# A chain of eight sub-layers on one core: weights of six stages prepared inside the norm ahead of them, and DMA queues of the narrow attentions rearranged

## The edit

Each of the six stages becomes a generator. It first hands out two functions: `loads`, which SyncE runs in the norm's block, and `splits`, which VectorE runs there between its last square (or copy) and the eight products. Parts of the preparation that use TensorE stay in a block behind the norm. For l3f only the load moves. In l0a the k rows are loaded on ScalarE's queue, and sums, outputs and inverses on SyncE's. In l2a TensorE computes the far scores at the head of step 1 of each batch, and the output projection and the weighting of v come earlier in that step; its queues stay as they are. The diff, cut:

```diff
@@ -68,6 +68,10 @@
 
         with self.nc.Block() as block:
             yield block
+        self.clear()
+
+    def clear(self):
+
         numbers = sorted(s.num for s in self.sems)
         with self.nc.Block() as block:
             @block.gpsimd
...
+class Side:
+
+
+    def __init__(self, loads, splits):
+        self.loads, self.splits = loads, splits
+
+
+def beside(stage, norm):
+    norm(next(stage))
+    for _ in stage:
+        pass
+
+
+def layer_norm(nc, layer, c, src, dst, side, eps=0):
 
 
 
@@ -127,6 +118,10 @@
 
         def chunk(buf, n):
             return buf[:, n * TOKENS // CHUNKS:(n + 1) * TOKENS // CHUNKS]
+
+        @block.sync
+        def _(sp):
+            side.loads(sp)
 
         @block.tensor
         def _(pe):
...
@@ -167,13 +162,14 @@
                 hold(dve, sq_ready, n + 1)
                 nc.vector.tensor_scalar(tokens(dst, n), centred[s][:, :], 1.0, None, ALU.mult).then_inc(copied, 1)
             sweep(dve, SLOTS, 0, 1, UNITS // SLOTS, UNITS // SLOTS, step)
+            side.splits(dve)
             for n in range(CHUNKS):
                 dve.wait_ge(copied, (n + 1) * UNITS // CHUNKS)
                 dve.wait_ge(rstd_ready, n + 1)
                 nc.vector.tensor_tensor(chunk(dst, n), chunk(dst, n), chunk(rstd, n), ALU.mult)
 
 
-def unit_norm(nc, layer, c, src, dst, eps=0, out=None):
+def unit_norm(nc, layer, c, src, dst, side=None, eps=0, out=None):
 
     SLOTS, CHUNKS = 8, 8
     ON_ACT = (0, 1, 7, 12)
...
@@ -228,10 +224,17 @@
                 if n not in ON_ACT:
                     hold(dve, var_done, n - SLOTS + 1)
                     nc.vector.tensor_tensor(sq[n % SLOTS][:, :], tokens(src, n), tokens(src, n), ALU.mult).then_inc(dve_sq, 1)
+            if side is not None:
+                side.splits(dve)
             dve.wait_ge(act_sq, len(ON_ACT))
             for n in range(CHUNKS):
                 dve.wait_ge(rstd_ready, n + 1)
                 nc.vector.tensor_tensor(chunk(dst, n), chunk(src, n), chunk(rstd, n), ALU.mult).then_inc(normalised, 1)
+
+        if side is not None:
+            @block.sync
+            def _(sp):
+                side.loads(sp)
 
         if out is not None:
             @block.sync
...
@@ wide_attention: the block of its own before held the same lines @@
+            def loads(sp):
+                for dst, src in ((sq_[:, :, :], w["wq"].rearrange("p (h r) -> p h r", h=16)),
+                                 (sk_[:, :, :], w["wk"].rearrange("p (h r) -> p h r", h=16)),
+                                 (sv_[:, :], w["wv"])):
+                    sp.dma_start(dst, src).then_inc(loaded, 16)
+                sp.dma_start(so_[:, :, :], w["wo"]).then_inc(wo_loaded, 16)
+                sp.wait_ge(loaded, 48)
+                sp.wait_ge(wo_loaded, 16)
+
+            def splits(dve):
+                dve.wait_ge(loaded, 48)
+                n = 0
+                for stage, (high, low), scale in ((sq_[:, :, 0:D], wq, SCALE), (sk_[:, :, 0:D], wk, 1.0),
+                                                  (sv_[:, :].rearrange("p (h d) -> p h d", d=D), wv, 1.0)):
+                    high_v, low_v = (t[:, :].rearrange("p (h d) -> p h d", d=D) for t in (high, low))
+                    nc.vector.tensor_scalar(high_v, stage, scale, None, ALU.mult).then_inc(high_ready, 1)
+                    n += 1
+                    dve.wait_ge(high_ready, n)
+                    nc.vector.scalar_tensor_tensor(low_v, stage, scale, high_v.bitcast(FP32), ALU.mult, ALU.subtract)
+                dve.wait_ge(wo_loaded, 16)
+                centre_outputs(nc, dve, so_[:, :, :], wo_mean[:, :], centred, 0)
+                dve.wait_ge(centred, 3)
+                nc.vector.tensor_copy(wo[0][:, :, :], so_[:, :, :]).then_inc(high_ready, 1)
+                dve.wait_ge(high_ready, n + 1)
+                nc.vector.tensor_tensor(wo[1][:, :, :], so_[:, :, :], wo[0][:, :, :].bitcast(FP32), ALU.subtract)
+
+            yield Side(loads, splits)
+            ks.clear()
...
@@ gated_mlp @@
+            def loads(sp):
+                for dst, name in ((s12[:, :], "w12"), (sh[0][:, :], "h1"), (sh[1][:, :], "h2"), (scales[:, :], "scales")):
+                    sp.dma_start(dst, w[name]).then_inc(loaded, 16)
+                sp.dma_start(s3[:, :, :], w["w3"].rearrange("p (m o) -> p m o", m=4)).then_inc(loaded, 16)
+                sp.wait_ge(loaded, 80)
+
+            def splits(dve):
+                dve.wait_ge(loaded, 80)
+                n = 0
+                for stage, (high, low) in ((s12, w12), (sh[0], wh[0]), (sh[1], wh[1])):
+                    nc.vector.tensor_copy(high[:, :], stage[:, :]).then_inc(high_ready, 1)
+                    n += 1
+                    dve.wait_ge(high_ready, n)
+                    nc.vector.tensor_tensor(low[:, :], stage[:, :], high[:, :].bitcast(FP32), ALU.subtract)
+
+            yield Side(loads, splits)
+            b_scale = ks.bank("b_scale")
...
@@ chunked_attention @@
+            def splits(dve):
+                dve.wait_ge(wo_loaded, 16)
+                centre_outputs(nc, dve, wo[:, :, :], wo_mean[:, :], centred, 0)
+                dve.wait_ge(loaded, 16 * 7)
+                n = 0
+                for stage, (high, low) in ((rq, wq), (rk, wk)):
+                    nc.vector.tensor_scalar(high[:, :], stage[:, :], 1.0, None, ALU.mult).then_inc(high_ready, 1)
+                    n += 1
+                    dve.wait_ge(high_ready, n)
+                    nc.vector.tensor_tensor(low[:, :], stage[:, :], high[:, :].bitcast(FP32), ALU.subtract)
+                for h in range(H):
+                    nc.vector.tensor_copy(mask[:, h, :], rm[:, :])
+
+            yield Side(loads, splits)
+            b_turn, b_m = ks.bank("b_turn", 2), ks.bank("b_m", 2)
...
+                    dve.wait_ge(m_done, 1)
+                    nc.vector.tensor_scalar(wm[0][:, :], b_m[:, :], 1.0, None, ALU.mult).then_inc(high_ready, 1)
+                    dve.wait_ge(high_ready, 3)
+                    nc.vector.tensor_tensor(wm[1][:, :], b_m[:, :], wm[0][:, :].bitcast(FP32), ALU.subtract)
...
@@ -1745,10 +1770,10 @@
         if NC == 1:
             d_q, d_k = ([nc.dram_tensor(f"{layer}_d{n}{b}", (P, 3, SEQ), FP32, kind="Internal").ap() for b in range(2)]
                         for n in "qk")
-            STORES, LOADS = 4, HT + 1
+            STORES, LOADS, K_LOADS = 4, HT, 1
         else:
             d_qk = [nc.dram_tensor(f"{layer}_dqk{b}", (2, 2, NC * P, SEQ), FP32, kind="Internal").ap() for b in range(2)]
-            STORES, LOADS = 2, 3 * HT + 3
+            STORES, LOADS, K_LOADS = 2, 3 * HT, 3
         d_inv = [nc.dram_tensor(f"{layer}_dinv{b}", (P, 32), FP32, kind="Internal").ap() for b in range(2)]
 
         s_near = k.bank("s_near")
...
@@ -1821,6 +1846,7 @@
             def scores_near(n):
                 i, g = n // 4, n % 4
                 hold(pe, qk_loaded, 16 * LOADS * (i + 1))
+                hold(pe, k_loaded, 16 * K_LOADS * (i + 1))
                 hold(pe, near_top, n)
                 nc.tensor.matmul(s_near[:, :], c.ident_b[:, :], c.mask_q[:, :, :], start=True, stop=True,
                                  skip_group_check=True)
@@ -1912,18 +1938,24 @@
                 i, s, m = n // 4, n % 4, n - LAG
                 if live_quad(n) and s == 1:
                     scores_near(n)
+                if live_quad(n) and s == 1 and NC == 2:
+                    scores_far(n)
                 if live_quad(m):
                     scores_t(m, 0)
                 if live_quad(n) and s != 1:
                     scores_near(n)
                 if live_quad(m) and s != 1:
                     scores_t(m, 1)
-                if live_quad(n):
+                if live_quad(n) and (s != 1 or NC == 1):
                     scores_far(n)
+                if s == 1 and live_batch(i - 4) and NC == 2:
+                    project_out(i - 4)
                 if live_quad(m) and s == 1:
                     scores_t(m, 1)
-                if s == 1 and live_batch(i - 4):
+                if s == 1 and live_batch(i - 4) and NC == 1:
                     project_out(i - 4)
+                if live_quad(m - 1) and s == 1 and NC == 2:
+                    weigh_v(m - 1)
                 if live_quad(m):
                     scores_t(m, 2)
                 if s == 2 and live_batch(i + 2):
@@ -1931,7 +1963,7 @@
                         project_qk(i + 2, part)
                 if s == 3 and live_batch(i + 2):
                     project_v(i + 2)
-                if live_quad(m - 1):
+                if live_quad(m - 1) and (s != 1 or NC == 1):
                     weigh_v(m - 1)
                 if s == 3 and live_batch(i):
                     turn_tops(i)
@@ -1983,6 +2015,13 @@
                 hold(act, inv_loaded, 64 * (i - 1))
                 hold(act, inv_stored, 16 * i)
                 nc.scalar.dma_start(d_inv[i % 2], inv[i % 2][:, :]).then_inc(inv_stored, 16)
+
+            def load_k(j):
```

(180 more changed lines are left out.)

21 lines of the change are left out of this document (2 added, 19 removed).

## What the kernel has to compute

```python
x = layernorm(x + L0_attn(x))   # 16 heads of 8, ALiBi bias, causal softmax, biases
x = layernorm(x + L0_ffn(x))    # reglu with a mix of each token and the one before it
x = layernorm(x + L1_attn(x))   # 16 heads of 64, causal
x = layernorm(x + L1_ffn(x))    # own LayerNorm, dequantised 128 -> 512 -> 128, silu
x = layernorm(x + L2_attn(x))   # 16 heads of 16 (8 real, 8 imaginary), causal
x = layernorm(x + L2_ffn(x))    # silu gate, two 512 x 512 with gelu, 512 -> 128
x = layernorm(x + L3_attn(x))   # 8 heads of 128, chunks of 64 with a decayed state
x = layernorm(x + L3_ffn(x))    # ternary weights from means of sizes, plus low rank
```

## Baseline

| | value |
|---|---|
| Time before, median of 3 | 4372.15 us (4370.5 to 4373.39) |
| Profiled execution | 4371.88 us, span 4370.1 us |
| TensorE (PE) busy | 3945.5 us, 90% |
| VectorE (DVE) busy | 2538.8 us, 58% |
| ScalarE (ACT) busy | 2401.6 us, 55% |

### Profiler output for the unedited kernel

One profiled execution on the slowest core, in us unless ns is written; L12 is line 12 of the kernel. 1 busy time (PEld: TensorE's weight loads), 2 busy tenths in 40 slices (PEclk: granted clock), 3 DMA queues, 4 the chain that ended last, 5 costly groups with the idle time before them and its releaser, 6 DMA issues. The chain is left out here.

```text
span 4370.1 us, 83699 instructions
## 1 busy us (share of the span) xinstructions
PE 3945.5 (90%) x29915; PEld 3021.6 (69%) x30073; DVE 2538.8 (58%) x4316; ACT 2401.6 (55%) x5300; POOL 1230.8 (28%) x1307
## 2 busy tenths in 40 slices
PE   5999976999999999968799995999979999999968
PEld 4766643777777777734677773788858888888844
DVE  4666554555555555543566664545445777777756
ACT  3555544666666666655355554554544555555534
POOL 2322200433334333400233330000004555555500
PEclk9999987999999999989899997999988999999989
DMA  4444300000000000000688871000000000000000
GB/s 132 127 127 124 94 7 29 1 2 1 1 2 1 1 1 1 1 10 11 169 196 195 198 173 42 1 1 1 1 22 1 1 1 2 1 2 1 1 6 39
DMA packets 201335, 188.84 MB, mean 43 GB/s; under 512 B 37641, under 2 KB 196952, under 8 KB 200298
## 3 DMA queue, kind: packets, MB, share of 16 engines
q1 hardware_dynamic: 164704, 163.64, 13.8%
q10 hardware_dynamic: 36240, 19.94, 2.3%
HBM read 104.71 MB, written 63.96 MB: 39 GB/s over the span
## 5 line engine op out<-in xcount | busy, mean ns | idle before, releaser
L445 ACT ACTIVATE l1a_probs<-l1a_scores,l1a_top 128x128 f32<-128x128 f32 (+1 forms) x1024 | 423.9, 428 | 6.0 <-DVE l1a_top L488 5.9
L1946 ACT ACTIVATE l2a_pt<-l2a_s_t 128x512 f32<-128x512 f32 x384 | 224.3, 606 | 238.9 <-PE l2a_s_t L1815 224.2
L541 POOL TENSOR_TENSOR l1a_probs<-l1a_probs,l1a_inv 128x256 f32<-128x256 f32 x256 | 157.2, 614 | 683.2 <-DVE l1a_inv L494 683.2
L1946 ACT ACTIVATE l0a_pt<-l0a_s_t 128x512 f32<-128x512 f32 x384 | 226.9, 602 | 209.3 <-PE l0a_s_t L1815 154.6
L437 ACT ACTIVATE l1a_qk<-l1a_b_p 128x512 f32<-128x512 f32 x256 | 153.0, 598 | 304.5 <-PE l1a_b_p L356 304.5
L1574 POOL TENSOR_TENSOR l3a_raw<-l3a_raw,l3a_rms 128x1024 f32<-128x1024 f32 x64 | 184.8, 2906 | 390.1 <-DVE l3a_rms L1457 390.1
L543 POOL TENSOR_TENSOR l1a_probs<-l1a_probs,l1a_inv 128x512 f32<-128x512 f32 x256 | 266.7, 1042 | 0.0
L2128 POOL TENSOR_SCALAR_AFFINE_SELECT l2a_pt<-l2a_pt 128x512 f32<-128x512 f32 x256 | 164.1, 641 | 349.7 <-ACT l2a_pt L1946 349.4
L1569 POOL TENSOR_TENSOR l3a_sq<-l3a_raw 128x1024 f32<-128x1024 f32 x128 | 239.7, 1893 | 5.7 <-ACT l3a_raw L1382 5.7
L389 PE MATMUL l1a_scores<-l1a_qk 64*128 64x128 f32 (+1 forms) x2048 | 237.8, 351 | 0.0
L404 PE MATMUL l1a_b_o<-l1a_probs_t,l1a_vb 128*64 128x256 f32 (+1 forms) x2048 | 223.0, 338 | 4.0 <-DVE l1a_ot L507 3.4
(11 more groups left out here) (366 smaller groups left out, 10421.6 us busy)
## 6 DMA issues: line engine op xcount, KB each, us to landing
l2a_dqk<-l2a_qk SPq DMA_DIRECT2D x64, 512.0 KB, 4.0
l2a_qz<-l2a_dqk SPq DMA_DIRECT2D x192, 128.0 KB, 3.9
l2a_kz<-l2a_dqk SPq DMA_DIRECT2D x96, 256.0 KB, 5.5
l0a_qz<-l0a_dq SPq DMA_DIRECT2D x128, 96.0 KB
l0a_kz<-l0a_dk SPq DMA_DIRECT2D x32, 384.0 KB
l0a_dq<-l0a_qk SPq DMA_DIRECT2D x32, 256.0 KB, 2.2
l0a_dk<-l0a_qk SPq DMA_DIRECT2D x32, 256.0 KB, 2.5
l2a_o_c<-l2a_o_raw ACTq DMA_DIRECT2D x128, 64.0 KB, 4.0
```

What stands on the lines that cost most here:

```text
L445: last = nc.scalar.activation(probs[n % KEPT][:, hh, cols], scores[n % 2][:, hh * BANK + cols.start:hh * BANK + cols.stop], ACT.Exp, bias= ...
L541: nc.gpsimd.tensor_tensor(kept[:, :, 0:HALF], kept[:, :, 0:HALF], scale[:, 0, :].unsqueeze(2).to_broadcast([P, 2, HALF]), ALU.mult)
L1946: nc.scalar.activation(pt[m % PT][:, u, :, :], s_t[n % 2][:, :].rearrange("p (h t) -> p h t", h=4), ACT.Exp, scale=a.scale).then_inc(exp_r ...
```

## Timing with the edit

Change in run time: -1.5%.

| | before | after |
|---|---|---|
| Median, measured together (4 runs each) | 4371.32 us | 4305.23 us (4303.07 to 4309.51) |
| Profiled span | 4370.1 us | 4301.3 us |

The ratio is 0.9848 with a 95% interval of 0.9836 to 0.986: 66.1 us less. The two profiled executions differ by 68.8 us of span. The table shows where this time comes and goes. A gap runs from the end of a norm's last product to the first work on x in the stage behind it; the steps of a narrow attention run from its first to its last maximum over near scores, and its tail from there to its last addition to x.

The account below looks back on a forecast made before the run. TensorE was taken to idle between stages, waiting for the norm, the weights and VectorE's splits. Gaps 57 us plus 15 us (l0a 10, l2a 5) made 72 us, so 4300 us, range 4278 to 4323.

Parts of the forecast that it names:

- The gaps between a norm and the stage behind it: Six gaps before l0f, l1a, l1f, l2f, l3a, l3f: load waits go and most splits hide, gaining 57 us in sum.
- VectorE's wait in front of the norm's products hides the splits: Norms: 3.5 us of l1a's 10.3 hide and 7 stay; splits of l0f, l1f, l2f and l3a hide whole.
- l0a, forecast as 10 us: l0a: exponentials wait 47.0 us behind output copies' issue on ScalarE's queue; six issues a batch leave, one comes: 10 us gained.
- That cap: l0a: TensorE is busy 477.4 of 505.0 us, so the gain was put at 10 us, a third of its idle time.
- l2a, forecast as a gain of 5 us by far scores that fill a wait: l2a: far scores put before the 9.8 us wait for the negated tops' transfer fill some of it, gaining 5 us.
- The adverse case: l0a: five more transfers a batch on SyncE's queue delay q rows, 3 us in each of 32 batches: 96 us, 4396 us.

## Review

### Why the prediction was right in its sum and wrong in two of its terms

The main cause of the 66 us (4371.32 to 4305.23 us) is the preparation of six stages' weights inside the norms. With that alone the kernel took 4314.31 us against 4368.66, 54 us less (43 to 58 by the interval). With l0a's queues rearranged as well it took 4294.94 us, 19 us less, of which its steps show 16. The new order in l2a takes some 6 back.

The sum of the forecast, 57 us for the gaps, 10 for l0a and 5 for l2a, was 72 us. It came within 6 us of the measured 66, but partly by luck: l0a brought 6 to 9 us more than forecast and l2a 11 us less, and the two errors nearly cancel.

- **The gaps between a norm and the stage behind it, forecast to shrink by 57 us: right.** From the end of the norm's last product to the first work on x the two traces have 63.9 us less over six stages, and the second norm, ln1, grew by 6.6 us: 57.3 net. The forecast for l0f, l1a, l1f, l2f, l3a and l3f was 5, 13, 9.5, 18, 7 and 5 us, and the traces have 5.2, 12.5, 8.7, 18.8, 7.2 and 4.9.
- **That VectorE's wait in front of the norm's products hides the splits: right, and shown.** With the loads left under the norms but the splits in a block behind them the kernel took 4333.01 us, 28 us more. Some 4 us of these are the six more block changes, which leaves about 24 us, somewhat less than half of the 54, for the hiding. The loads under the norms bring the other half. The hiding is bounded by the wait: a centring norm has 3.5 us of it, and l1a's 10.3 us of splits lengthened the norm by 6.6.
- **l0a, forecast as 10 us: right in mechanism, mis-sized.** ScalarE issued six transfers a batch between exponentials, and TensorE waited for its exponentials: 8.3 us over the steps, and 0.1 us with the issues moved to SyncE's queue. The steps took 464.2 us in place of 480.1, 15.9 us less. (The tail behind them was 2.9 us shorter, but one kernel with l0a's code of before had a tail of 30.1 us in place of 32.7, so this part is not shown to come from the queues.) The term was held down to a third of TensorE's idle time because TensorE was busy 94% of the stretch. That cap was no cap: idle time fell by half, from 17.4 to 9.0 us, and busy time fell by 7.4 us with the same work. Of these, 2.4 lie in the transposed scores, whose matmuls are recorded with 466 ns in place of 473; where the other 5 lie was not found. The Trainium skill, Perfetto Trace Analysis, Identifying the Most-Contended Engine, warns that matmul busy time is not a good measure of how close a kernel is to roofline. This trace agrees, by those 7.4 us; the page's reason is that pipelined instructions look smaller, and here the busy time of the slower kernel was the larger one.
- **Which move in l0a counts.** With outputs, sums and inverses moved and the k rows not, the kernel took 4304.69 us, as with both. With the k rows' move and not the other it took 4343.94 us, 30 us more than the kernel with the weights alone. About 18 of these lie in l0a's steps, which took 498.2 us: a third issue, of 0.42 us, then stood in front of an exponential, and TensorE's waits for exponentials went from 7.7 to 23.2 us in 400 us of the stage. Some 6 are l2a's new order, which that kernel also had; the rest was not located. The k load is nearly free on ScalarE's queue only once the outputs have left it. The Trainium skill, DMA: Bandwidth & Descriptors, Issuing engines are not separate DMA queues, says that starting transfers on several engines "will only save the time on the sequencer it takes to initiate the DMA". The runs agree on what is saved; they add that this time, 0.3 to 0.7 us an issue, was worth 16 us to a stage in which TensorE waits for ScalarE's exponentials.
- **l2a, forecast as a gain of 5 us by far scores that fill a wait: wrong, in its sign.** The far scores did fill the wait for the negated tops: it fell from 9.8 to 2.0 us on the weight loads. But other waits took its place. TensorE's wait for the exponentials in the steps rose from 5.9 to 10.6 us, idle time of its weight loads for which the profile shows no wait rose from 18.8 to 30.9 us, and the steps took 522.0 us in place of 521.5. In the tail the granted clock was 0.72 in place of 0.86: it fell to 0.50, its lower level of 1.2 GHz, behind two waits for exponentials, 11 us after the last near scores, where before it held at 1.00 until some 20 us after them. The same sixteen matmuls took 1.51 us in place of 0.86, and the tail 34.2 us in place of 30.0. The order alone, on the kernel before, took 4375.98 us against 4369.84, a ratio of 1.0016 (1.0007 to 1.0025). The forecast took a wait that a rearrangement fills for a gain, without asking what waits where the moved work had stood.
- **The adverse case, q rows that come late by SyncE's queue: did not occur.** The near scores' wait for the q rows fell from 5.0 to 1.6 us in 400 us of l0a, and even with the k rows on that queue too the kernel took 4304.69 us.

What stays open: the tail explains 4.2 us of the order's cost of about 6, and the trace of the order alone shows no longer steps; where the rest lies was not found. No run shows by itself that the earlier fall of the clock follows from the order. It rests on the traces: four of five kernels with the new order have a tail of 34.1 to 34.2 us and the fifth 32.1, and of three with the old one two have 30.0 and 30.6 and one 32.3, with the clock fallen.

### What to carry to other kernels

Where a stage begins with loads and VectorE work that need nothing of the stage before, put the loads anywhere under that stage and the work into the exact place where its engine waits, and count what hides by the wait's length, not by the stage's. When one engine both computes and issues transfers, price each issue as work of that engine between its instructions, and move the issues to a queue whose engine does nothing else; add none before others have left. A wait filled by moving work forward is a gain only if nobody waits for the work that is now later. Look at a stage's tail too: here one short wait more went with an earlier fall of TensorE's clock and 4 us.

### What the runs showed of the hardware that was not expected

- One more issue of 0.42 us a batch among ScalarE's exponentials cost about 0.6 us a batch: the steps of l0a took 498.2 us in place of 480.1 over 32 batches.
- TensorE's recorded busy time is not the time of its work: 463.8 and 456.3 us for the same matmuls at the same mean clock of 0.99.
- The clock fell in the middle of a run of matmuls, behind waits of under 1 us: in l2a's tail it fell after waits of 0.68 and 0.93 us, and the mean over the tail was 0.72 where it had been 0.86. The kernel with l2a's old order and the rest of the change had runs that scattered over 18 us, and its slowest run had the lower mean clock, 0.961 against 0.966 for its fastest.
